# Another order of gathers and of attention behind the stream of a two-layer graph attention kernel

**Profile.** How to read it: one execution, slowest core, us unless ns; L and a number is a source line. 1 busy time by engine, 2 the same in 40 slices (tenths; PEclk the granted TensorE clock), 3 DMA queues, 4 the chain that set the end, 5 groups by cost and what they waited for, 6 DMA issues and landing times.

```text
span 1186.4 us, 17843 instructions
## 1 busy us (share of the span) xinstructions
PE 864.2 (73%) x4448; PEld 631.3 (53%) x4448; DVE 696.3 (59%) x3393; ACT 593.5 (50%) x1748; POOL 650.5 (55%) x663
## 2 busy tenths in 40 slices
PE   0776697787877787787877787765551577788787
PEld 0552254564545455454654455544541567788776
DVE  7134546655654765666577766775536554566675
ACT  2771446676676767666666766665331111122221
POOL 1000444354345335455656777777776777777771
PEclk9985568878788878977788868865575776676787
DMA  8799999999999999999999999942122233332331
GB/s 287 282 362 391 411 397 402 384 411 388 388 408 391 393 398 409 398 388 396 394 384 405 394 383 373 393 155 46 41 56 49 63 68 69 66 72 67 73 75 34
DMA packets 86433, 324.57 MB, mean 274 GB/s; under 512 B 16897, under 2 KB 41814, under 8 KB 53568
## 3 DMA queue, kind: packets, MB, share of 16 engines
q1 hardware_dynamic: 49328, 277.65, 59.4%
q0 software_dynamic: 20544, 37.84, 12.5%
q10 hardware_dynamic: 16464, 7.98, 2.6%
HBM read 316.02 MB, written 12.85 MB: 277 GB/s over the span
## 4 chain that ended last, share of the span: by engine, by line
DMA 32%; PE 24%; POOL 19%; issue 11%; ACT 8%; DVE 5%; ACTq 0%; SPq 0%; DVEq 0%; POOLq 0%
DMA ring<-adj 31%; PE ps_code L1006 10%; POOL shared L547 8%; POOL ring L547 7%; PE ps_sum L949 3%; PE ps_sum L954 3%; POOL shared L514 2%; PE ps_move L929 2%; ACT shared L637 1%; POOL ring L533 1%; ACT shared L700 1%; PE ps_sum L951 1%; PE ps_sum L945 1%; PE ps_h L909 1%; PE ps_h L973 1%
## 5 line engine op out<-in xcount | busy, mean ns | idle before, releaser
L514 POOL DMA_INDIRECT shared<-table,idx_all x320 | 319.9, 1000 | 390.8 <-DVE idx_all L1640 300.3
L1006 PE MATMUL ps_code<-ring,fold_w 128*128 128x512 fp8e5 x1024 | 349.2, 474 | 90.1 <-DMA ring<-adj 89.1
L1006 PEld LDWEIGHTS ps_code<-ring,fold_w 128*128 128x128 fp8e5 x1024 | 104.3, 115 | 235.6 <-issue 192.3
L547 POOL DMA_INDIRECT shared<-table,idx_all x108 | 107.2, 992 | 37.0 <-issue 37.0
L1585 DVE COPY keys<-ps_h 128x2 f32<-128x2 f32 x32 | 5.1, 160 | 200.3 <-PE ps_h L965 200.3
L533 POOL DMA_INDIRECT early_buf<-table,idx_all x80 | 89.7, 1121 | 40.8 <-issue 23.5
L547 POOL DMA_INDIRECT ring<-table,idx_all x96 | 93.0, 969 | 29.3 <-issue 29.3
L677 ACT ACTIVATE pick<-shared 128x1024 f32<-128x1024 uint8 x64 | 67.1, 1048 | 69.6 <-PE ps_sum L954 69.6
L685 ACT ACTIVATE score<-score 128x34 f32<-128x34 f32 (+3 forms) x64 | 17.2, 269 | 168.2 <-DVE score L1266 167.9
L949 PE MATMUL ps_sum<-shared,ident 128*128 128x128 f32 x464 | 90.7, 341 | 8.3 <-DVE own L1355 7.9
L663 ACT ACTIVATE code_sb<-ps_code 128x512 f32<-128x512 f32 x64 | 38.1, 595 | 111.8 <-PE ps_code L1006 111.8
(11 more groups left out here) (212 smaller groups left out, 1968.6 us busy)
## 6 DMA issues: line engine op xcount, KB each, us to landing
ring<-adj SPq DMA_DIRECT2D x256, 1024.0 KB, 9.2
shared<-table,idx_all POOLq DMA_INDIRECT x428, 2.6
table<-tab ACTq DMA_DIRECT2D x16, 264.0 KB, 17.1
out<-x_sb SPq DMA_DIRECT2D x32, 128.0 KB, 2.0
table<-tab ACTq DMA_DIRECT2D x27, 132.0 KB, 10.0
ring<-table,idx_all POOLq DMA_INDIRECT x132, 2.6
early_buf<-table,idx_all POOLq DMA_INDIRECT x80, 5.8
table<-tab SPq DMA_DIRECT2D x5, 132.0 KB, 2.1
```

The costliest lines, as they stand in the source:

```text
L514: nc.gpsimd.indirect_dma_start(to, None, tables[0][0:N, :], bass.IndirectOffsetOnAxis(ap=idx_all[:, 2 * m + s, k:k + 1], axis=0), bounds_c ...
L547: nc.gpsimd.indirect_dma_start(to, None, tables[1], bass.IndirectOffsetOnAxis(ap=idx_all[:, 2 * a + s, k:k + 1], axis=0))\
L1006: done = nc.tensor.matmul(ps_code[:, s, :], fold_w[:, fold, :], ring8[:, slot, k, :, 0], start=(fold == 0), stop=(fold == FOLDS - 1))
```

**Starting point.**

| | before |
|---|---|
| median of 3 runs | 1189.42 us |
| profiled execution | 1188.16 us |
| its span | 1186.4 us |
| TensorE, VectorE, ScalarE, GpSimd busy | 864.2, 696.3, 593.5, 650.5 us |
| chain that ended last | DMA 32%, PE 24%, POOL 19%, issue 11%, ACT 8%, DVE 5% |
| granted TensorE clock, mean | 0.763 |

**Task.**

```python
h = jnp.maximum(_layernorm(x, axis=-1), 0.0)
x = x + _L0_gnn_ref(h, adj, ...)     # 1 head
h = jnp.maximum(_layernorm(x, axis=-1), 0.0)
x = x + _L1_gnn_ref(h, adj, ...)     # 4 heads of 32

# each layer, per head:
Wh = h @ W
e = leaky_relu(Wh @ a_src + (Wh @ a_dst).T, 0.2)
alpha = softmax(where(adj > 0, e, -inf))
out = alpha @ Wh
```

**Change tried.** GpSimd: behind the stream the last pairs' gathers are no longer alternated with two tiles of a quad each. Pair 29 comes first, then two tiles of quad 13, then pairs 30 and 31, then the other five half quads. VectorE: the attention of pair 28 is interleaved with the listing of pair 31 and the packing of pairs 30 and 31, and its rows are weighted by ScalarE; the norm of a pair follows within the next pair's attention; the flag is worked out ahead of pair 31's attention; the summing of quad 12 goes behind the flag, to quads 13 to 15. ScalarE and TensorE are put in the matching order. In every step of the stream TensorE makes the spans ahead of the row sums instead of behind them and the last fold.

```diff
--- before.py
+++ after.py
@@ -555,11 +555,11 @@
                 if j >= 0:
                     gather_early(j, range(QUAD))
             last = [(j, t) for j in range(STREAM_EARLY, EARLY) for t in range(0, QUAD, 2)]
-            for m in range(NG - LAG + 1, NG):
-                j, t = last.pop(0)
-                gather_early(j, (t, t + 1))
-                gather_first(m)
-            for j, t in last:
+            gather_first(NG - 3)
+            gather_early(last[0][0], (last[0][1], last[0][1] + 1))
+            gather_first(NG - 2)
+            gather_first(NG - 1)
+            for j, t in last[1:]:
                 gather_early(j, (t, t + 1))
             for g in range(seen_pairs(EARLY - 1), NG):
                 pool.wait_ge(table1_stored[g], 16)
@@ -809,33 +809,32 @@
             act.wait_ge(empty_row_stored, 32)
             for g in range(1, NG):
                 stream_step(g, g % 2, False, g + 1 < NG)
-            residual(0, NG - LAG - 1, 1)
-            early_exps(STREAM_EARLY - 1)
+            a = NG - LAG
             distances(NG - 2)
+            exps(0, a)
             store_picks(NG - 2)
+            residual(0, a - 1, (a - 1) % 2)
             note_lists(NG - 1)
             distances(NG - 1)
+            weigh(a)
             store_picks(NG - 1)
-            deviations(NG - LAG - 1)
-            for a in range(NG - LAG, NG):
-
+            weigh_packed(a)
+            deviations(a - 1)
+            load_picks(a + 1, a + 1, (a + 1) % 2, True)
+            relu_pair(a - 1, a - 1, a + 1)
+            copy_ht(a - 1)
+            copy_table(a - 1, a - 1)
+            for a in range(NG - LAG + 1, NG):
+                residual(0, a - 1, (a - 1) % 2)
+                deviations(a - 1)
                 exps(0, a)
-                if a > NG - LAG + 1:
-                    copy_ht(a - 3)
-                    copy_table(a - 3, a - 3)
+                relu_pair(a - 1, a - 1, a + 1)
                 if a + 1 < NG:
                     load_picks(a + 1, a + 1, (a + 1) % 2, True)
-                if a > NG - LAG:
-                    residual(0, a - 1, (a - 1) % 2)
-                    relu_pair(a - 2, a - 2, a)
-                    deviations(a - 1)
-            copy_ht(NG - 3)
-            copy_table(NG - 3, NG - 3)
+                copy_ht(a - 1)
+                copy_table(a - 1, a - 1)
             residual(0, NG - 1, 1)
-            relu_pair(NG - 2, NG - 2, NG)
             deviations(NG - 1)
-            copy_ht(NG - 2)
-            copy_table(NG - 2, NG - 2)
             relu_pair(NG - 1, NG - 1, NG + 1)
             copy_ht(NG - 1)
             copy_table(NG - 1, NG - 1)
@@ -864,7 +863,7 @@
                             nc.scalar.activation(d_score, d_score, ACT.Exp, bias=d_top[:, 0:1])\
                                 .then_inc(d_exps_ready, 1)
             with act.Else():
-                for j in range(STREAM_EARLY, EARLY):
+                for j in range(STREAM_EARLY - 1, EARLY):
                     early_exps(j)
                 load_picks(NG, 0, 0, True)
                 for a in range(NG):
@@ -1040,33 +1039,35 @@
                     send_probs(a, b, 1)
                 if folding:
                     fold(g + 1, 6)
+                spans(g - 1)
                 if steady or a >= 0:
                     sum_rows(0, a)
                 if folding:
                     fold(g + 1, 7)
-                spans(g - 1)
 
             for g in range(1, NG):
                 stream_step(g, g % 2, False, g + 1 < NG)
-            send_back(NG - LAG, (NG - LAG) % 2, 1)
+            a = NG - LAG
+            send_back(a, a % 2, 1)
             owner_info(NG - 2)
+            send_probs(a, a % 2, 1)
             spans(NG - 1)
             owner_info(NG - 1)
-            for a in range(NG - LAG, NG):
+            sum_rows(0, a)
+            turn(a - 1)
+            project(1, a - 1)
+            for a in range(NG - LAG + 1, NG):
+                if a == NG - 1:
+                    pe.wait_ge(flag_in, 1)
+                    nc.tensor.matmul(ps_flag, ones_f[:, 0:1], any_flag[:, :], start=True, stop=True)\
+                        .then_inc(flag_summed, 1)
+                send_back(a, a % 2, 1)
                 send_probs(a, a % 2, 1)
-                if a + 1 < NG:
-                    send_back(a + 1, (a + 1) % 2, 1)
                 sum_rows(0, a)
-                if a > NG - LAG:
-                    turn(a - 2)
-                    project(1, a - 2)
-            turn(NG - 2)
-            project(1, NG - 2)
+                turn(a - 1)
+                project(1, a - 1)
             turn(NG - 1)
             project(1, NG - 1)
-            pe.wait_ge(flag_in, 1)
-            nc.tensor.matmul(ps_flag, ones_f[:, 0:1], any_flag[:, :], start=True, stop=True)\
-                .then_inc(flag_summed, 1)
 
             pe.wait_ge(flag_ready, 1)
             dense = pe.value_load(dense_flag[0:1, 0:1])
@@ -1796,74 +1797,83 @@
                 if attending:
                     packed_weights(0, a, after)
 
-            def list_pair(lists):
-
+            def last_lists():
+
+                a = NG - LAG
+                lists, packs = Listing(NG - 1, 1), Packing(NG - 2)
+                put_back(0, a)
+                add_direct(a)
                 lists.split_first()
                 lists.rest_after(0)
+                packs.take_spans()
+                packs.take_ends()
                 lists.split_rest(1)
+                after = add_packed(0, a)
                 lists.rest_after(1)
+                after = leaky(0, a, after)
                 lists.split_rest(2)
+                after = mask(0, a, after)
                 lists.rest_after(2)
+                packs.map_pick()
                 lists.keys_of_found()
+                after = row_max(0, a, after)
                 lists.note_left()
                 lists.candidates()
+                minus_max(0, a, after)
                 lists.find_self()
+                packs.take_info()
                 lists.drop_self()
+                packs.ranks()
                 lists.first_keys()
+                packs.places()
                 lists.early_keys()
+                packs.own_keys()
                 lists.later_candidates()
+                packs.packed_keys()
                 lists.later_keys()
+                packs.packed_indices()
                 lists.other_candidates()
+                after = row_total(0, a)
                 lists.more_keys()
+                after = invert(0, after)
                 lists.other_keys()
-
-            def last_lists():
-
-                packs = Packing(NG - 2)
+                normalise(0, a, after)
+                norm, packs = Norm(a - 1), Packing(NG - 1)
+                norm.stats()
+                norm.aggregate()
                 packs.take_spans()
                 packs.take_ends()
                 packs.map_pick()
+                packed_weights(0, a, place_probs(0, a))
                 packs.take_info()
-                list_pair(Listing(NG - 1, 1))
-                for m in range(NG - 2, NG):
-                    if m == NG - 1:
-                        packs = Packing(m)
-                        packs.take_spans()
-                        packs.take_ends()
-                        packs.map_pick()
-                        packs.take_info()
-                    packs.ranks()
-                    packs.places()
-                    packs.own_keys()
-                    packs.packed_keys()
-                    packs.packed_indices()
-
-            def last_attention(a, last_norm):
-
-
+                packs.ranks()
+                packs.places()
+                packs.own_keys()
+                packs.packed_keys()
+                packs.packed_indices()
+                norm.invert_std()
+                norm.shifts()
+
+            def last_attention(a):
+
+                put_back(0, a)
+                add_direct(a)
+                norm = Norm(a - 1)
+                norm.stats()
+                norm.aggregate()
                 after = add_packed(0, a)
                 after = leaky(0, a, after)
                 after = mask(0, a, after)
                 after = row_max(0, a, after)
                 minus_max(0, a, after)
+                norm.invert_std()
+                norm.shifts()
                 after = row_total(0, a)
                 after = invert(0, after)
                 normalise(0, a, after)
                 weigh_direct(a)
-                if a > NG - LAG:
-                    last_norm.invert_std()
-                    last_norm.shifts()
                 packed_weights(0, a, place_probs(0, a))
-                if a + 1 < NG:
-                    put_back(0, a + 1)
-                    add_direct(a + 1)
                 weigh_packed(a)
-                norm = last_norm
-                if a > NG - LAG:
-                    norm = Norm(a - 1)
-                    norm.stats()
-                    norm.aggregate()
-                return norm
 
```

(33 more changed lines are left out.)

**Predicted.** From the end of the adjacency stream on, GpSimd was taken as the bound, one indirect gather every 1.30 us. 3.8 us saved less 0.4 us taken back gave 1189.42 - 3.4 = 1186.0 us, range 1181.5 to 1188.8.

**After the run.** Change in run time: +1.5%.

The changed kernel took 1207.55 us (median of 4 runs, 1203.67 to 1211.09) against 1189.85 us for the kernel before on the same chip. The ratio is 1.015, with a 95% interval of 1.0121 to 1.0179: it is slower by about 17.7 us. I had forecast 1186.0 us.

A forecast was written before the change was run, and what follows sets the result against it.

The forecast's parts named there:

- The step that failed: TensorE's stream order: sending the spans ahead of the row sums should not delay the folds; no size given.
- The opposite case: In the stream: TensorE frees the ring later, 0.2 us in each of 31 steps, giving 1192.2 us; slower had chance 0.09.
- the steps behind the stream: GpSimd after the adjacency stream: late gathers start at about 895.8 us instead of 899.64, 3.8 us saved.
- The wait before the last quads' gathers: GpSimd at 809 us: gathering pair 29 first makes the wait, 1.07 us above the usual 0.30, vanish.
- the idle before the late gathers: GpSimd's 4.34 us idle for the last pair's table rows: store done at about 881 us, ahead of the last quad gather.
- 1.58 us had been kept ahead of the first late gather: GpSimd: late gathers start 1.58 us after its last quad gather ends at about 894.2 us, so at 895.8 us.
- Pair 31's indices: Ready at 830.54 us before; GpSimd asks for them near 842, leaving 11 us for the new interleaving of listing and attention.
- the tail at 3.4 us: Behind the stream: 3.8 us saved ahead of the late gathers, less 0.4 us taken back, saves 3.4 us.
- 0.4 us for quad 12's sum moved past the flag: VectorE: the moved sum adds some 4 us before a 4.14 us late pair wait, mostly absorbed; 0.4 us for slowed gathers.

**Why the prediction was wrong.**

**The main cause.** In the stream, each 1 MB load of the adjacency waits for a slot of a ring of four, and a fold on TensorE frees one; a pair of row tiles takes eight folds, 0 to 7. In every step, TensorE was told to make the spans ahead of the row sums. The spans are three small matmuls that say where each row's packed neighbours lie, and they need the pair's new neighbour lists. The row sums add up the output rows of a finished pair, in 28 passes. The first sums of directly gathered rows then started 4.02 us behind fold 6 instead of 1.57 us. The row sums stood as one block between the spans and the last fold, and the longest stretch without a fold grew from 6.05 to 8.56 us. A step of the stream took 24.10 us instead of 23.00 us over pairs 5 to 16, and by the start of pair 28's gathers the kernel was 17.1 us behind. The proof is two runs: with only this order put back the changed kernel took 1184.0 us (0.9964 of the kernel before), and with only this order changed the kernel before took 1215.7 us (1.0202).

**The step that failed** is the sentence that sending the spans ahead of the row sums in the stream "should not delay the folds, and may give a little". No row of the trace stood behind it. I had looked at the order in which ScalarE releases the two, lists first and then weighted packed rows, and concluded that the row sums wait no longer than they did. That holds for their last part only. Their first third, 1.3 us of matmuls at full clock, needed neither, and used to fill TensorE's time before the lists came. With that third alone put ahead of the spans again the kernel took 1187.81 us (0.9992 of the kernel before). So where I had put nothing, each step of the stream cost 1.1 us over pairs 5 to 16. I had also counted only TensorE's waiting and not its clock: the granted clock in the late sums was 0.63, where it had been 0.87.

**The opposite case** was that TensorE, told to wait for the spans ahead of its row sums, frees the ring later in every step. It had the right mechanism as far as it went, but the wrong size: 0.2 us in a step, a guess without a row, where 1.1 us was measured over pairs 5 to 16. It had neither the block of work that moves to behind the wait nor the clock. Nor would reading the spans as something that VectorE misses have helped: it did wait 200.3 us for them in the kernel before, in 31 waits. After, that fell to 66.0 us, and the time went to waiting for the residual (the sums added into x, on which the next norm waits), 168.8 us in all.

**Right were the steps behind the stream.** The wait before the last quads' gathers and the idle before the late gathers should save 3.8 us; between pair 28's start and the first late gather 4.6 us were saved (116.26 to 111.66 us). Part of the difference is that 1.58 us had been kept ahead of the first late gather, where GpSimd now idled 0.30 us. Pair 31's indices were in time: they were ready at 848.45 us, and GpSimd went on to pair 31 at 859.67 us, 0.30 us behind the gather before. In all I had put the tail at 3.4 us, and with the stream's order put back it measured 0.36% or 4.3 us (2.6 to 5.9 us by the interval). Where the prediction gave back 0.4 us for quad 12's sum moved past the flag, the traces are less kind: the part from the first late gather to VectorE's last instruction took 280.8 to 283.2 us in the five kernels with the new tail and 280.0 and 279.8 us in the two with the old one. If that sum is the whole difference, the term was 0.8 us or more, up to 3.2; no run takes it alone.

**What stays open** is how the late block costs its time. Two things came together in the slow kernels: the row sums start late, and they run slowly. The granted clock around them was 0.63 to 0.68 in the three slow kernels and 0.87 to 0.94 in the four others, so most of them ran at the 1.2 GHz level and not at 2.4 GHz. In one step of the changed kernel, TensorE was busy 1.11 us from 337 to 339 us and 0.75 us from 339 to 341 us, the last of it a wait of 1.52 us for a load in front of fold 6; the granted clock was 1.00 until then, 0.61 from 341 to 343 us and 0.50 from 343 to 347 us, while the row sums ran. The Trainium skill, "TensorE: Matmul & The Clock Gate", section "What's actually happening", says that the clock depends on how busy TensorE has been recently; the row sums at half the clock after a sparse stretch agree with that.

The pairs of the changed kernel, sorted by that clock, point to it strongly. In five of its pairs 5 to 29 (8, 16, 19, 23 and 28) the direct-slot sums ran at 1.00. From the first to the last they took 2.5 us, fold 7 came 5.2 to 6.1 us behind fold 6, and the next pair's fold 6 came 22.8 us behind, where the kernel before took 23.5 us on the mean of the same pairs. In the other twenty, at 0.50 to 0.68, they took 3.5 to 4.5 us, fold 7 came 6.3 to 11.3 us behind, and the next fold 6 24.4 us behind. So the late order lost nothing in the five pairs at full clock, and the loss lies in the steps at the lower clock. A lower clock alone is not enough either: in the kernel before, nine of these pairs were at 0.80 or less, and took 23.6 us against 23.4 us for the others. This sorts pairs and is no experiment: no run holds the clock and changes the order, and what makes a step sparse may slow it by itself.

The late residual is no loss by itself. In the kernel with the first third of the sums put ahead again, VectorE waited 120.7 us for it from 120 to 760 us, almost as long as in the changed kernel (132.4 us; 8.7 us in the kernel before), and that kernel took 0.9992 of the time before. Nor is it the late fold 7 alone: putting fold 7 ahead of both, which frees its slot at once, gave back about a third (1199.44 us), and left a 7.43 us stretch without a fold, between fold 7 and the next pair's fold 0. The DMA engines still moved only 376 and 381 GB/s there, from 240 to 360 and from 360 to 480 us, at a busy share of 1.00; the kernel before moved 398 and 397. Why they were busy and slower isn't known.

**What to carry to other kernels.**

Before you move a waiting instruction up in an engine's queue, list what then stands behind it and did not need that wait: it was filling the gap. Look at the granted clock of the moved work too, as it may run slower behind a gap. Do not take a longer wait at its consumer for the loss: VectorE's wait for the residual grew from 8.7 to 120.7 us in a kernel that lost nothing. And when a change in a steady loop seems free, price it at what one step can lose, times the number of steps. Here 1.1 us in each of the 12 steps of pairs 5 to 16 made 13 us, and 0.45 us in each of the 14 behind them (24.27 against 23.82 us) another 6. Pair 28's gathers started 17.1 us late, nearly four times the 4.6 us gained behind the stream.

**What the runs showed of the hardware that was not expected.**

The same row-sum matmuls ran at a mean granted clock of 0.63 or of 0.87, depending on what stood ahead of them: six direct-slot passes took 0.83 us at the full level (in the kernel before at 354.36) and 1.49 us at the half (in the kernel after at 344.49). Reordering alone moved TensorE between its two levels in most pairs: all direct-slot sums of a pair took 2.5 us in the changed kernel's pairs at the full level and 4.5 us in those at the half.

The loads answered to the longest stretch without a fold more than to which fold was late: over pairs 5 to 16, the four kernels up to 6.75 us had steps of 22.87 to 23.14 us, and the three with 7.43 us or more had 23.90 to 24.26 us. With 4 slots of 1 MB at 397 GB/s, the ring holds about 10.6 us of loads. The same three kernels are those at the lower clock, so the runs don't show that the stretch is what the loads answered to.
